# Attention in four batches of eight key blocks per tile, with the last maxima of a batch in the scores' banks

## What was changed

The tile's blocks are worked in four batches of eight. A batch's scores and maxima are laid out in 40 places for each head (32 scores, 8 maxima, the maxima at the places in MAX_SLOTS and the last), and the products with the values of the same eight blocks follow. The first seven maxima of each head go to the ring, the eighth to a scores' bank. The maxima of a tile are now taken from the last batch two tiles before it, eight blocks, and from the first three batches one tile before it, 24 blocks. Turning the maxima, the denominators, the copy of the output and its normalisation move to the ends of batches, and the copy of the output has two slots.

```diff
 RING = 3
-DEN_USE, TURN_USE = 24, 61
-TURN_BEFORE = 10
+BATCHES = ((0, 8), (8, 8), (16, 8), (24, 8))
+LAST = len(BATCHES) - 1
+DEN_BATCH = 1
...
 DMA_JTS = [j for j in range(JT) if j % PSLOTS in DMA_SLOTS]
...
 POOL_OPS = len(POOL_JTS) - 1
 KM_DMAS, KAB_DMAS, QM_DMAS, QAB_DMAS = 3, 4, 1, 1
...
-        part_max = sb("p2_part_max", [P, QB])
+        part_max = sb("p2_part_max", [P, D])
...
+        out_raw = sb("p2_out_raw", [P, 2, CH])
         den_raw = sb("p2_den_raw", [P, CH])
...
-        def use_of(c, s, h):
-            u = 8 * ((c - 1) % NCH) + 2 * s + 1 - h
-            return u + (u >= DEN_USE) + (u + 1 >= TURN_USE)
-        def taken_through(tile, c, s, h):
-            return UNITS * (tile - 1) + 8 * c + 2 * s + 1 - h + 1
+        def taken_in(b):
+            first, blocks = BATCHES[b]
+            return (2, 0) if b == LAST else (1, first + BATCHES[LAST][1])
+        def taken(tile, b, i, h):
+            return UNITS * tile + 2 * (BATCHES[b][0] + i) + 2 * BATCHES[LAST][1] + 1 - h + 1
...
+        def taking(tile, b):
+            return tile + taken_in(b)[0] < TILES
+        uses = []
+        for tile in range(-1, TILES):
+            for b, (first, blocks) in enumerate(BATCHES):
+                if tile < 0 and b < LAST:
+                    continue
+                if b == LAST and tile + 1 < TILES:
+                    uses.append(("turn", tile + 1))
+                if taking(tile, b):
+                    uses += [("max", tile, b, i, h) for i in range(blocks - 1) for h in (1, 0)]
+                if b == DEN_BATCH and tile > 0:
+                    uses.append(("den", tile - 1))
+        uses.append(("den", TILES - 1))
+        place = {use: index for index, use in enumerate(uses)}
+        def ring_bank(*use):
+            return ring[:, place[use] % RING, :]
+        def late_bank(b, h):
+            return scores[:, sum(BATCHES[b]) % 2, h, :]
         @block.sync
...
-            def bank_free(tile, use, start):
-                before = use - RING
-                if before == DEN_USE:
-                    if not start:
-                        wait(pe, den_copied, tile)
-                elif before == TURN_USE:
-                    wait(pe, r_copied, tile + 2)
+            def bank_free(*use):
+                if place[use] < RING:
+                    return
+                kind, tile, *which = uses[place[use] - RING]
+                if kind == "den":
+                    wait(pe, den_copied, tile + 1)
+                elif kind == "turn":
+                    wait(pe, r_copied, tile + 1)
                 else:
...
-            def maximum_ahead(tile, slot, c, s, h, start):
-                if s == 0 and h == 1:
-                    ahead = tile + 1 if c else tile + 2
-                    if c == 0:
-                        wait(pe, qm_loaded[slot], 16 * QM_DMAS * (ahead // 2 + 1))
-                    wait(pe, km_loaded[c], 16 * KM_DMAS * (ahead // NCH + 1))
-                bank_free(tile, use_of(c, s, h), start)
-                maximum(slot, c, s, h, ring[:, use_of(c, s, h) % RING, :]).then_inc(max_ready, 1)
-            def turn_maxima(tile, chunk_ahead=True):
+                    wait(pe, max_read, taken(tile, *which))
+            def maximum_ahead(tile, b, i, h):
+                later, first = taken_in(b)
+                ahead, jt = tile + later, first + i
+                if h == 1 and jt == 0:
+                    wait(pe, qm_loaded[ahead % 2], 16 * QM_DMAS * (ahead // 2 + 1))
+                if h == 1 and jt % 4 == 0:
+                    wait(pe, km_loaded[jt // 4], 16 * KM_DMAS * (ahead // NCH + 1))
+                if i == BATCHES[b][1] - 1:
+                    if tile >= 0:
+                        wait(pe, probs_ready, 2 * (JT * tile + sum(BATCHES[b]) - 2) + h + 1)
+                    else:
+                        wait(pe, first_read, 2 * JT)
+                    out = late_bank(b, h)
+                else:
+                    bank_free("max", tile, b, i, h)
+                    out = ring_bank("max", tile, b, i, h)
+                maximum(ahead % 2, jt, h, out).then_inc(max_ready, 1)
+            def turn_maxima(tile):
                 wait(pe, r_ready, tile + 1)
-                if chunk_ahead:
-                    bank_free(tile - 1, TURN_USE, False)
-                nc.tensor.matmul(ring[0:QB, TURN_USE % RING, 0:P], part_max[:, :], neg_ident[:, :],
+                bank_free("turn", tile)
+                nc.tensor.matmul(ring_bank("turn", tile)[0:D, 0:P], part_max[:, :], neg_ident[:, :],
                                  start=True, stop=True).then_inc(r_turned, 1)
...
+            def score(tile, slot, b, jt, h, term):
+                if term == 0 and JT * tile + jt >= 2:
                     wait(pe, probs_ready, 2 * (JT * tile + jt - 2) + h + 1)
+                if term == 0 and jt == BATCHES[b][0]:
+                    before = (tile, b - 1) if b else (tile - 1, LAST)
+                    if taking(*before):
+                        wait(pe, max_read, taken(*before, BATCHES[before[1]][1] - 1, h))
...
-            def attend(tile, slot, start=False, ahead=2):
+            def attend(tile, slot):
                 wait(pe, qab_loaded[slot], 16 * QAB_DMAS * (tile // 2 + 1))
-                for step in range(STEPS):
-                    wait(pe, kab_loaded[step], 16 * KAB_DMAS * (tile // NCH + 1))
-                    chunk = (step + 1) % NCH
-                    maxima = ahead >= (1 if chunk else 2)
-                    for i in range(5 * STEP):
-                        if step == STEPS - 1 and i == TURN_BEFORE and ahead:
-                            turn_maxima(tile + 1, chunk_ahead=(ahead == 2))
-                        for h in range(2):
-                            b, place = divmod(i, 5)
-                            taking = place == (0 if h else 4)
-                            if not taking:
-                                score(tile, slot, STEP * step + b, h, place - h, start)
-                            elif maxima:
-                                maximum_ahead(tile, 1 - slot if chunk else slot, chunk, b, h, start)
-                    if step == 0 and not start:
-                        for jt in range(JT - STEP, JT):
-                            times_v(tile - 1, jt)
-                    if step == 1 and not start:
+                for b, (first, blocks) in enumerate(BATCHES):
+                    if b == LAST and tile + 1 < TILES:
+                        turn_maxima(tile + 1)
+                    scored, maxima = [0, 0], [0, 0]
+                    for i in range(5 * blocks):
+                        for h in (1, 0) if i == 5 * blocks - 1 else (0, 1):
+                            if i in MAX_SLOTS[h] or i == 5 * blocks - 1:
+                                if taking(tile, b):
+                                    maximum_ahead(tile, b, maxima[h], h)
+                                maxima[h] += 1
+                            else:
+                                j, term = divmod(scored[h], 4)
+                                if term == 0 and h == 0 and (first + j) % 4 == 0:
+                                    wait(pe, kab_loaded[(first + j) // 4], 16 * KAB_DMAS * (tile // NCH + 1))
+                                score(tile, slot, b, first + j, h, term)
+                                scored[h] += 1
+                    if b == 0 and tile > 0:
                         wait(pe, out_copied, tile)
-                    if step >= 1:
-                        for jt in range(STEP * (step - 1), STEP * step):
-                            times_v(tile, jt)
-                    if step == 2 and not start:
-                        denominators(tile - 1, last_tile=(ahead == 0))
+                    for jt in range(first, first + blocks):
+                        times_v(tile, jt)
+                    if b == DEN_BATCH and tile > 0:
+                        denominators(tile - 1)
...
+            def copy_out(tile):
                 wait(act, probs_used, JT * (tile + 1))
-                if not first:
-                    wait(act, normalised, tile)
-                nc.scalar.copy(out_raw[:, :], out_ps[:, :]).then_inc(out_copied, 1)
+                wait(act, normalised, tile - 1)
+                nc.scalar.copy(out_raw[:, tile % 2, :], out_ps[:, :]).then_inc(out_copied, 1)
...
             def attend(tile, start=False):
+                if not start:
+                    copy_out(tile - 1)
                 for jt in range(JT):
+                    if jt == sum(BATCHES[DEN_BATCH]) and not start:
+                        copy_denominators(tile - 1)
                     for h in range(2):
                         exponentials(tile, jt, h, start)
-                    if jt == STEP and not start:
-                        copy_out(tile - 1)
-                    if jt == 3 * STEP - 1 and not start:
-                        copy_denominators(tile - 1)
...
-            def maxima(ahead, c, blocks=range(4)):
-                for s in blocks:
```

(173 more changed lines are left out.)

5 lines of the change are left out of this document (removed).

## What the kernel has to compute

```python
q = to_tokens(_conv1x1(fmap, wq, gain_in))      # (8, 4096, 64), fp32
k = to_tokens(_conv1x1(fmap, wk, gain_in))
v = to_tokens(_conv1x1(fmap, wv, gain_in))
AA = jnp.sum(q * q, axis=-1)
qk = jnp.einsum('bid,bjd->bij', q, k)
sim = -(AA[:, :, None] + AA[:, None, :] - 2.0 * qk) * scale
attn = jax.nn.softmax(sim, axis=-1)
out = jnp.einsum('bij,bjd->bid', attn, v)
```

## Where the time went without the edit

| | |
|---|---|
| time, median of 3 runs | 2790.97 us (2788.86 to 2791.75) |
| profiled execution: its own time | 2787.18 us |
| profiled execution: span | 2785.4 us |
| TensorE (PE) busy | 2677.5 us, 96% |
| GpSimd (POOL) busy | 1925.0 us, 69% |
| VectorE (DVE) busy | 1885.4 us, 68% |
| ScalarE (ACT) busy | 1303.8 us, 47% |
| mean granted TensorE clock | 0.982 |

### Profiler output for the unedited kernel

The page is one execution under the profiler, slowest core; times in us unless marked ns, Lnnn a source line. Parts: engine busy times, 40 slices in busy tenths (PEclk is TensorE's granted clock), DMA queues, the critical chain, the costliest instruction groups (busy, mean ns, idle before and its releaser), DMA issues. The chain is left out here.

```text
span 2785.4 us, 45726 instructions
## 1 busy us (share of the span) xinstructions
PE 2677.5 (96%) x16420; PEld 1657.6 (60%) x16420; DVE 1885.4 (68%) x2601; ACT 1303.8 (47%) x2402; POOL 1925.0 (69%) x1085
## 2 busy tenths in 40 slices
PE   4999779999999999999999999999999999999797
PEld 3888545555555555555555555555555555555485
DVE  6333387777777777777777777777777777773267
ACT  2444225555555555555555555555555555555313
POOL 1111237888888888888887888888878888888403
PEclk9999879999999999999999999999999999999899
DMA  5444544555566645455666555446665545554543
GB/s 217 157 155 152 167 127 103 107 107 107 106 126 143 167 105 107 106 107 108 125 148 160 111 109 108 105 107 126 143 165 110 109 104 111 107 106 100 158 154 121
DMA packets 178930, 352.38 MB, mean 127 GB/s; under 512 B 47650, under 2 KB 64608, under 8 KB 177696
## 3 DMA queue, kind: packets, MB, share of 16 engines
q0 software_dynamic: 55296, 201.35, 36.4%
q1 hardware_dynamic: 123424, 148.31, 16.3%
HBM read 89.03 MB, written 59.11 MB: 53 GB/s over the span
## 5 line engine op out<-in xcount | busy, mean ns | idle before, releaser
L759 DVE SCALAR_TENSOR_TENSOR p_run_max<-p_ring,p_aa_col,p_run_max 128x512 f32<-128x512 f32 x1922 | 1310.3, 743 | 532.6 <-PE p_ring L590 507.6
L720 ACT ACTIVATE p_probs<-p_scores 128x512 f32<-128x512 f32 x2048 | 1106.0, 599 | 1021.9 <-PE p_scores L630 986.5
L871 POOL TENSOR_TENSOR p_den_pool<-p_den_pool,p_probs 128x1024 f32<-128x1024 f32 x576 | 1487.0, 2582 | 47.9 <-ACT p_probs L720 15.6
L630 PE MATMUL p_scores<-p_q_hl,p_k_hl 64*128 64x512 f32 x6144 | 1177.3, 396 | 0.0
L630 PEld LDWEIGHTS p_scores<-p_q_hl,p_k_hl 64*128 64x128 f32 x6144 | 784.8, 185 | 288.1 <-issue 212.0
L638 PE MATMUL p_out<-p_probs,p_v 128*64 128x512 f32 x4096 | 935.1, 598 | 0.0
L590 PE MATMUL p_ring<-p_q_max,p_k_max 64*128 64x512 f32 x1984 | 724.1, 417 | 6.5 <-DVE p_run_max L758 4.6
L630 PE MATMUL p_scores<-p_q_ext,p_k_ext 64*128 64x512 f32 x2048 | 674.0, 390 | 0.0
L638 PEld LDWEIGHTS p_out<-p_probs,p_v 128*64 128x64 f32 x4096 | 271.0, 136 | 532.1 <-issue 379.7
L880 POOL DMA_DIRECT2D p_den_dma<-p_probs x352 | 309.6, 880 | 244.7 <-ACT p_probs L720 127.1
L590 PEld LDWEIGHTS p_ring<-p_q_max,p_k_max 64*128 64x128 f32 x1984 | 364.6, 184 | 49.6 <-DVE p_run_max L759 5.4
(11 more groups left out here) (115 smaller groups left out, 1582.4 us busy)
## 6 DMA issues: line engine op xcount, KB each, us to landing
p_den_dma<-p_probs POOLq DMA_DIRECT2D x384, 512.0 KB, 4.5
q_scratch<-p_qk_st SPq DMA_DIRECT2D x32, 512.0 KB, 2.8
k_scratch<-p_qk_st SPq DMA_DIRECT2D x32, 512.0 KB, 2.8
p_q_hl<-q_scratch SPq DMA_DIRECT2D x32, 512.0 KB, 5.3
p_k_hl<-k_scratch SPq DMA_DIRECT2D x32, 512.0 KB
p_x<-x_in SPq DMA_DIRECT2D x8, 1024.0 KB, 12.4
v_scratch<-p_v_and_sq SPq DMA_DIRECT2D x32, 256.0 KB, 2.3
p_q_max<-q_scratch SPq DMA_DIRECT2D x32, 256.0 KB, 3.9
```

What stands on the lines that cost most here:

```text
L630: last = nc.tensor.matmul(scores[:, jt % 2, h, :], weight, moving, start=(term == 0), stop=(term == 3))
L720: nc.scalar.activation(probs[:, jt % PSLOTS, h, :], scores[:, jt % 2, h, :], ACT.Exp, scale=0.25).then_inc(probs_ready, 1)
L759: return nc.vector.scalar_tensor_tensor(out=run_max[:, h, :], in0=scored, scalar=own, in1=run_max[:, h, :], op0=ALU.add, op1=ALU.max)
L871: nc.gpsimd.tensor_tensor(den_pool[:, slot, :, :], before, probs[:, jt % PSLOTS, :, :], ALU.add).then_inc(pool_added, 1)
```

## A guess before measuring

TensorE was taken to bound the attention stage: 0.37 us for each of 128 batches gives 47 us, less 13 us for late maxima and a few us at the end, leaving about 32 us: 2758 us, 8 in 10 between 2743 and 2783.

## Timing with the edit

Faster: a run takes 1.5% less time than it did.

| | before | after |
|---|---|---|
| time, median | 2790.49 us (4 runs, 2788.86 to 2791.75) | 2746.32 us (4 runs, 2745.47 to 2752.20) |
| ratio | | 0.9847, 95% interval 0.9829 to 0.9864 |
| span of the profiled execution | 2785.4 us | 2745.1 us |
| TensorE busy | 2677.5 us | 2635.6 us |
| a tile's period, median of 29 in the trace | 69.59 us | 68.09 us |

The kernel became 44.2 us faster. A tile's period is read from one tile's product of the denominators to the next; 31 tiles at 1.50 us less each are 46.5 us. By the median times 2 us of that are lost outside the regular tiles, by the two profiled executions 6 us.

What follows compares the result with a forecast made beforehand.

Steps and rivals of the forecast that it cites:

- TensorE bounds the attention: Attention stage: TensorE hardly idles there, so only what its own order wastes can be won.
- About one ring wait: Forty places of scores: later maxima stand six places apart, 1.37 us for two takings of 0.66, leaving about one wait.
- priced together at 0.37 us: Scores of a step: 0.11 us lost at the first place and 0.25 us over the last four, saved per batch.
- stay 7.18 us: Products with the values of eight blocks: their time was to remain at 7.18 us.
- 9.5 us: Scores part of a batch: about 9.5 us where two steps took 9.88.
- 9.6 with the late maxima: End of a batch's scores: late maxima wait for ScalarE to empty the scores' bank, 0.1 us a batch, 13 us.
- 0.27 us a batch had been forecast: Each of 128 batches: 0.37 us won, with 0.1 us taken off for the late maxima.
- the 1 to 1.5 us that a tile needs beside its steps: Each tile: denominators and the turn take 1 to 1.5 us beside eight steps of 68.2 us.
- A few us at the end: End of the kernel: a few us lost because GpSimd has eight blocks to sum instead of four.
- just keep TensorE's pace: GpSimd's summing: already behind; if it sets the pace, only about 14 us are won.
- The other fear: VectorE's denominator sum: late GpSimd DMAs hold TensorE up 1.5 us a tile beyond the gain, ending near 2805 us.

Runs made afterwards that it cites:

- the quicker VectorE and the lighter sums: Changed kernel with maxima over 384 columns, blocks 8 and 24 of each tile left out of the denominators, all maxima in the ring: 2708.31 us.
- the kernel with 384 columns: The changed kernel with VectorE's running maximum over 384 of 512 columns for all blocks but a tile's first: 2746.61 us, ratio 0.9827.

## Looking back

### Why the prediction was right, and what it had wrong

The prediction was 2758 us with a range of 2743 to 2783 us; measured were 2746.3 us, 44.2 us less than before. The direction held, and the time lies in the range near its low end.

**The main cause of the gain is one pair of TensorE's turns fewer in eight blocks: about 0.27 us, 128 times, 35 us. The product that turns a tile's row maxima, now between products and scores, brings another 9 us. The scores' banks lent to the late maxima let the gain arrive: without them half of it is lost.** A turn is the change from scores to products or back, and a place is the 0.23 us from one product of a head's scores to the next. TensorE never stands idle for long in the attention, and yet eight blocks took 17.04 us before and take 16.76 us now, 0.28 us less. Three terms make that up:

- One pair of turns fewer, 0.27 us less. With a running maximum over 384 of 512 columns, so that VectorE is quick enough, eight blocks took 16.68 us in the two steps of the kernel before. In one batch, with all maxima in the ring and two of a tile's twelve DMA sums left out, they took 16.49 us, of which 0.08 us are a delay that the changed kernel itself does not have; it stands behind a product that starts just as ScalarE is done with its bank. A second reading is the extra pair put into each batch: 17.00 us and not 16.64, so up to 0.36 us. In the matmuls' starts one sees 0.10 us at the first place of the scores, 0.09 us before the products and 0.14 us in the products.
- Fewer waits for VectorE to empty a bank of the ring, 0.16 us less. With 384 columns the kernel before needed 0.36 us less for eight blocks (one wait of 0.18 for each four blocks) and the changed one 0.12 us less; the same 0.08 us delay appears there in place of the wait, so its ring waits were 0.20 us.
- The late maxima (each head's eighth of a batch, which borrows a bank of the scores that ScalarE must empty first), 0.15 us more: with them in the ring, and VectorE quick enough for it, scores took 9.47 us and not 9.62.

The three come to 0.28 us. They are a chain of comparisons from one kernel to the other, so they had to add up; what is argued and not shown is that the 0.08 us belongs where it is put. The last two cancel within 0.01 us. That doesn't make the lent banks idle: with VectorE at its full columns and all sixteen maxima in the ring, the four batches took 2768.0 us, so only 22.5 of the 44.2 us were won. The scores of a batch took 9.94 us there, 0.47 more than with the quicker VectorE and the lighter sums, where the two steps of before lost 0.36 to the ring. How much of the gain is called the turns' and how much VectorE's hangs on the order in which the terms are taken; with VectorE made quicker in both kernels, a tile's period still fell by 0.79 us (68.40 to 67.61) of the 1.50.

**Steps that held.** TensorE bounds the attention, and only what its own order wastes could be won. Scores and maxima keep their rate, and only edges and waits shrink. About one ring wait is left in a batch: between its forty places for a product of each head, the median gaps show one of about 0.14 us at places 14 to 16 and 0.03 us at place 24.

**Steps that missed and cancelled by luck.** A pair of turns and a ring wait were priced together at 0.37 us, from the scores' side alone (0.11 at the first place, 0.25 over the last four), and the products were to "stay 7.18 us"; they fell to 7.02. The scores' part was to be 9.5 us, and 9.6 with the late maxima; it is 9.74. The late maxima cost 0.15 us against no wait, not 0.1. So the scores' side gave 0.14 us and not 0.27, and the products' side 0.14 and not nothing. Net, 0.27 us a batch had been forecast and 0.28 was measured.

**The step that was missing.** The product that turns the row maxima was counted only as a part of the 1 to 1.5 us that a tile needs beside its steps, with no gain. In the middle of a step's scores it cost 0.50 us; between products and scores, where TensorE turns anyway, it costs 0.21. That is 0.29 us a tile, 9 us in all, and most of the 12 us between 2758 and 2746. How much of it is the new place and how much the product's new shape of 64 columns is open. "A few us at the end" was also too dear: the last products and the wait for the last denominators rose from 12.0 to 12.9 us.

**What was feared.** GpSimd was said to be behind already and to just keep TensorE's pace, because its last DMA sum of a tile was issued 1.60 us into the next tile and came again 69.15 us later. That reading was wrong: any engine that TensorE feeds repeats at TensorE's period. Between 470 and 2560 us GpSimd stood 174.5 us for ScalarE's exponentials before (5.8 us a tile) and 229.5 us after (7.5 us a tile), so its own work didn't set the pace.

The other fear was that GpSimd's DMAs make VectorE's sum of the denominators late. In the changed kernel this does not happen, but it is close. With VectorE quicker and the tile's period 0.48 us shorter, the time stayed at 2746.6 us: VectorE stood 10.9 us for a DMA sum until 1495 us, and in that execution three tiles lasted 2.7 to 8.5 us longer and the end 8 us. With two of a tile's twelve DMA sums left out the same kernel took 2729.4 us. That mechanism was right, and this change stops within half a microsecond of tile period of it.

In the view of the sums' DMAs between 1440 and 1500 us of the kernel with 384 columns, the time from issue to landing was (min/median/max):

```profile
DMA to landing us min/median/max: 2.9/5.4/9.2
```

Over the whole of that kernel the median is 4.6 us. The Trainium skill, page "DMA: Bandwidth & Descriptors", section "Queues, rings and completion order", says that each DMA engine takes turns, packet by packet, between the queues that have work for it. The trace fits that without showing the turns themselves: the sums land later just where another queue loads 512 KB of keys and 256 KB of values at a time.

**The lent banks.** With all sixteen maxima in the ring of three the changed kernel took 21.7 us more. The lent banks do not remove a wait but exchange one on VectorE for a shorter one on ScalarE (41.3 us in 123 times, by the weight loads and matmuls of the late maxima); with VectorE quick enough for the ring, scores were 0.15 us shorter without them.

### What to carry to other kernels

On an engine that the profile shows as busy throughout, look at the distances between starts: the first matmul after a change of shape and the last before the next one tell what a turn costs on both sides, the side of the cheaper group too. Small odd matmuls may cost least where the engine turns anyway. A distance from tile to tile that equals the bound engine's shows no pace of the engine it feeds: look at what that engine waits for. When a step gets faster, ask which slower chain of another engine has just enough time now, for a gain can come in full in the tile's period and be given back at the few places where that chain is disturbed.

### What the runs showed of the hardware

- The turn costs on both sides. Sixteen products between scores take 3.58 us and thirty-two take 7.02, not 7.16, which is 0.14 us on the products' side; on the scores' side it is 0.10 us at the first place and 0.09 us after the last.
- At a granted clock of 1.00 (2.4 GHz) the products of the two heads start together, and a pair follows the other after 0.43 us (6.92 / 16, when another product with 64 columns follows). A pair of scores follows the other after 0.228 us. The Trainium skill, page "TensorE: Matmul & The Clock Gate", section "Wait — 56ns, not 53.3ns?", gives 215.7 ns from start to start for matmuls of 512 columns back to back. The pairs of scores, in their mixed order of 64-row tiles, are 6% above it, and the pairs of products take twice that.
- A product that came close behind ScalarE's release of its bank delayed its head: 0.08 us after the exponentials ended, the next start came 0.08 us late (medians of 122 batches), and 0.25 us after them it did not.
- A wait of 4.74 us of TensorE was followed by half the clock. In the table by stretches of the kernel with 384 columns (us, busy time and count of PE, PEld, DVE, ACT, POOL, then the granted clock):

```profile
1491.00:1495.40 4.40, 1.19 (x12) 0.63 (x8) 0.41 (x1) 1.68 (x3) 2.71 (x2) 1.00 0.63 119
1495.40:1502.20 6.80, 5.27 (x24) 5.24 (x26) 4.86 (x9) 2.33 (x5) 6.19 (x4) 0.50 0.49 134
1502.20:1510.00 7.80, 7.80 (x54) 5.20 (x53) 5.27 (x9) 4.87 (x9) 7.07 (x6) 1.00 0.54 118
```

  The granted clock was at 0.50 (1.2 GHz) for 6.8 us and matmuls took 0.62 us and not 0.39, so this wait on another engine cost more than its own length: that tile lost 7.5 us.
